# Jobs of the first DFT stage in fours instead of pairs, in a spectral-mixing kernel on eight cores

## The edit

The `s1` jobs of the next block are taken in fours, ahead of `s2` 0, `l1` 2, `l1` 4 and behind `l2` 5, where they were taken in pairs ahead of `s2` 0, `l1` 1, 2, 3, 4, 5 and `l2` 4, the last pair between `t` 4 and `i1` 2. The transposes `t` 0 and `t` 1, which stood together ahead of `l2` 4, now stand ahead of `l2` 4 and ahead of `l2` 5, in all four blocks.

```diff
 MLP_ORDER = (("s2", 0), ("s2", 1), ("l1", 0), ("s2", 2), ("l1", 1), ("l2", 0), ("s2", 3),
              ("l1", 2), ("s2", 4), ("l2", 1), ("l1", 3), ("l2", 2), ("l1", 4), ("l2", 3), ("l1", 5),
-             ("t", 0), ("t", 1), ("l2", 4), ("l2", 5))
-S1_PAIR_BEFORE = (("s2", 0), ("l1", 1), ("l1", 2), ("l1", 3), ("l1", 4), ("l1", 5), ("l2", 4))
+             ("t", 0), ("l2", 4), ("t", 1), ("l2", 5))
+S1_FOUR_BEFORE = (("s2", 0), ("l1", 2), ("l1", 4))
...
-            if (stage, j) in S1_PAIR_BEFORE:
-                jobs += some_s1(2)
+            if (stage, j) in S1_FOUR_BEFORE:
+                jobs += some_s1(4)
             jobs.append((stage, j, cb))
...
         if cb < last:
+            jobs += some_s1(4)
             jobs += [("i1", 0, cb), ("i1", 1, cb), ("t", 2, cb), ("t", 3, cb), ("t", 4, cb)]
             jobs += some_s1(S1_JOBS) + [("i1", 2, cb)] + (last_rows_back(cb) if cb < last - 1 else [])
```

## The program it belongs to

```python
# x: (4, 512, 128, 128) f32; 8 channel groups of 64; w*, b*: complex weights of two layers per group
Z = rfft2(x, axes=(-2, -1), norm='ortho')            # (4, 512, 128, 65)
hr, hi = complex_linear(Zr, Zi, w1, b1)              # per mode, 64 x 64 in each group
hr, hi = gelu(hr), gelu(hi)
yr, yi = complex_linear(hr, hi, w2, b2)
yr, yi = softshrink(yr, 0.01), softshrink(yi, 0.01)
Z_out = where(mode in [:64, :33], y, Z)
y = irfft2(Z_out, s=(128, 128), norm='ortho')
out = x + einsum('oc,bchw->bohw', fuse_w, y)         # 512 x 512 channel mix
```

## The kernel as it stood

| | |
|---|---|
| time, median of 3 runs | 487.21 us (486.32 to 503.0) |
| the profiled execution: time, span of its slowest core | 487.14 us, 485.4 us |
| TensorE matmul busy | 448.0 us, 92% |
| VectorE busy, ScalarE busy | 292.4 us (60%), 191.2 us (39%) |
| 44 to 104 us (block 0): TensorE, VectorE, ScalarE busy | 58.12, 33.72, 37.79 of 60 us |
| 104 to 164 us (block 1): the same | 58.12, 33.58, 37.02 of 60 us |
| 164 to 224 us (block 2): the same | 58.26, 35.35, 37.05 of 60 us |
| 224 to 270 us (block 3): the same | 40.34, 30.45, 30.92 of 46 us |

### One profiled run, no edit

One profiled execution on the slowest core, in us unless ns is written; L12 is line 12 of the kernel. 1 busy time (PEld: TensorE's weight loads), 2 busy tenths in 40 slices (PEclk: granted clock), 3 DMA queues, 4 the chain that ended last, 5 costly groups with the idle time before them and its releaser, 6 DMA issues.

```text
span 485.4 us, 9811 instructions; the slowest of 8 cores (480.9 to 485.4 us)
## 1 busy us (share of the span) xinstructions
PE 448.0 (92%) x3992; PEld 365.7 (75%) x3992; DVE 292.4 (60%) x594; ACT 191.2 (39%) x368; POOL 93.2 (19%) x93
## 2 busy tenths in 40 slices
PE   2569999899998999989996889999999999999996
PEld 2569888578785887758763568888888888888885
DVE  0222356743567445684588487777777777777762
ACT  1122567735677456774696222221222122112210
POOL 2000000100001000000020154334433443344330
PEclk9997999999999999999999999999999999999999
DMA  7999148895455945867214479777777776765113
GB/s 205 325 342 322 57 146 256 291 290 197 150 214 198 337 184 168 274 259 259 59 49 174 101 232 286 270 241 245 251 261 258 235 255 219 241 218 221 72 59 130
DMA packets 49563, 103.76 MB, mean 214 GB/s; under 512 B 3056, under 2 KB 35824, under 8 KB 41584
## 3 DMA queue, kind: packets, MB, share of 16 engines
q1 hardware_dynamic: 49072, 102.08, 62.8%
q0 software_dynamic: 448, 1.06, 0.9%
HBM read 69.58 MB, written 33.55 MB: 212 GB/s over the span
## 4 chain that ended last, share of the span: by engine, by line
PE 77%; DVE 9%; DMA 6%; ACT 3%; issue 3%; POOL 1%; SPq 1%; DVEq 0%; POOLq 0%
PE ps L379 12%; PE ps L381 12%; PE ps L380 12%; PE ps L429 10%; PE ps L404 10%; PE ps L415 6%; PE ps L417 6%; PE ps L373 6%; DMA xbuf<-xw 6%; PE ps L463 3%; DVE E_lo L616 2%; ACT shrunk L533 2%; DVE modes L606 2%; PE ps L437 1%; DVE V L631 1%
## 5 line engine op out<-in xcount | busy, mean ns | idle before, releaser
L379 PE MATMUL ps<-u_hi,fuse_hi 128*128 128x512 f32 x256 | 101.0, 395 | 2.9 <-POOL u_lo L698 1.9
L380 PE MATMUL ps<-u_lo,fuse_hi 128*128 128x512 f32 x256 | 100.8, 394 | 0.0
L381 PE MATMUL ps<-u_hi,fuse_lo 128*128 128x512 f32 x256 | 100.7, 394 | 0.0
L404 PE MATMUL ps<-cst,xbuf 128*64 128x66 f32 x2048 | 73.3, 234 | 20.0 <-DMA xbuf<-xw 15.9
L404 PEld LDWEIGHTS ps<-cst,xbuf 128*64 128x64 f32 x2048 | 68.5, 147 | 28.0 <-issue 21.8
L698 POOL TENSOR_TENSOR u_lo<-fuse_raw,u_hi 128x512 fp32r<-128x512 f32 x32 | 41.7, 1305 | 108.6 <-ACT u_hi L498 96.0
L379 PEld LDWEIGHTS ps<-u_hi,fuse_hi 128*128 128x128 f32 x256 | 48.2, 188 | 12.1 <-issue 2.5
L381 PEld LDWEIGHTS ps<-u_hi,fuse_lo 128*128 128x128 f32 x256 | 48.2, 188 | 10.8
L380 PEld LDWEIGHTS ps<-u_lo,fuse_hi 128*128 128x128 f32 x256 | 48.2, 188 | 8.4
L498 ACT ACTIVATE u_hi<-modes 128x512 fp32r<-128x512 f32 x32 | 20.2, 632 | 87.0 <-DVE modes L593 87.0
L698 POOL TENSOR_TENSOR u_lo<-modes,u_hi 128x512 fp32r<-128x512 f32 x32 | 41.2, 1288 | 67.3 <-ACT u_hi L498 52.6
(11 more groups left out here) (49 smaller groups left out, 519.8 us busy)
## 6 DMA issues: line engine op xcount, KB each, us to landing
xbuf<-xw SPq DMA_DIRECT2D x31, 1024.0 KB, 8.5
et<-spill SPq DMA_DIRECT2D x64, 256.0 KB, 5.2
xbuf<-xp SPq DMA_DIRECT2D x16, 1024.0 KB, 9.1
out<-ot_even SPq DMA_DIRECT2D x8, 1024.0 KB, 6.9
spill<-E_hi SPq DMA_DIRECT2D x14, 512.0 KB, 4.5
spill<-E_lo SPq DMA_DIRECT2D x14, 512.0 KB, 4.7
out<-modes SPq DMA_DIRECT2D x7, 1024.0 KB, 7.0
xbuf<-xw SPq DMA_DIRECT2D x2, 512.0 KB, 8.0
```

What stands on the lines that cost most here:

```text
L379: mm(mix_out(o), w_hi, u_hi[m % 2][:, k, :], start=(k == 0), stop=False)
L380: mm(mix_out(o), w_hi, u_lo[m % 2][:, k, :], start=False, stop=False)
L381: return mm(mix_out(o), w_lo, u_hi[m % 2][:, k, :], start=False, stop=(k == CB - 1))
L404: last = mm(bank(n, i // 4)[h0:h0 + H // 2, (i % 4) * SN:(i % 4 + 1) * SN], xc[:, q % XB, c0 + i, h0:h0 + H // 2], f_w, start=True, stop=True)
```

## Expected

TensorE was taken to set the pace, almost never idle, in the three blocks with next-block first-stage jobs. Their +6 us plus 1 in the last block made +7; a little less was taken: 493.5 us, range 487.5 to 498.5.

## On the chip

Slower: a run takes 4.2% more time than it did.

The changed kernel takes 508.52 us (median of 4; 505.57 to 560.9) against 488.39 us for the kernel before (median of 4, one run more than in the table before the change). The ratio is 1.0424, 95% interval 1.0385 to 1.0462: slower by about 20 us. The profiled execution took 508.97 us, its slowest core 507.2 us. In some runs part of the cores have a lower granted clock all the way through: the ratios leave such runs out, and where every run of a kernel was of that kind, its dies (four cores each) without such cores are compared by the median span of their cores, which is 501.8 to 505.7 us in the changed kernel and 483.3 and 482.8 us in the kernel before.

A forecast was written before the change was run, and what follows sets the result against it.

The forecast's parts named there:

- +7 us: Whole kernel: +6 us for three blocks plus 1 us in the last block; the forecast took a little less.
- Switches between first-stage and network jobs: In the three blocks carrying next-block first-stage jobs: a switch costs 0.19 us; four fewer give back 0.8 us a block.
- the 1.08 us wait of the transposes: End of a block: four first-stage jobs behind the last network job cover the transposes' 1.08 us wait for its result.
- The gap that lies open behind the transposes: Between transposes and third inverse job: no jobs left there, so about 2.3 us more of the gap lies open.
- A wait of 1.6 us on the third of the four first-stage jobs: Its PSUM slot waits for the second transpose's copies, which end behind the fifth network job's on VectorE; 1.6 us, estimated.
- The net of +2.0 us a block: Three blocks with next-block first-stage jobs: -0.8 - 1.1 + 2.3 + 1.6 = +2.0 us a block, +6 for three.
- V later by 1.8 us: Last block, first inverse job: V comes a subtraction pair (1.8 us) later in VectorE's order, of which 1 is counted.
- At the start, 0 to 2 us: Kernel start: two more jobs are wanted early from a stream of loads that is just in time; 0 to 2 us.
- part of the lag may be absorbed: Whole kernel: the reason given for taking a little less than the sum of +7 us.

## Review

### Why the prediction was wrong

The prediction was 493.5 us (487.5 to 498.5), slower by less than 2%; 508.5 us was measured. The direction was right. The size was not: +7 us were summed and about 6 forecast, and 20 came.

The main cause is that the change takes the last two first-stage jobs (`s1`) of a block out of the place between the last transpose and the third inverse job. TensorE then waits 3.4 us there for V, the transposed modes, which ScalarE and VectorE copy out of PSUM no faster than before, and on most cores its clock falls to half behind the wait: eight matmul records that took 3.67 us take 5.37. Opening that gap alone, in the kernel before, cost 8 us (ratio 1.0164). Filling it again in the changed kernel gave back some 12 of the 20 us (dies of four cores with a median span of 490.2 to 492.5 us, against 501.8 to 505.7). With the gap filled and the first two transposes put together again, the fours alone remain, and the ratio is 1.0036. The second cause is the spread of the first two transposes: in the last block V is ready later, the first inverse job waits 3.5 us and not 1.3, and six of eight cores run at half clock behind that too. Putting these transposes together again, with the gap left open, gave back 4 to 7 us.

Point by point:

- Switches between first-stage and network jobs, four fewer, 0.8 us a block, and the 1.08 us wait of the transposes: both were saved. The switches gave more than forecast, some 1.3 us a block by difference. But the fours brought a wait of 0.76 us that was not foreseen: the network job behind a four needs a PSUM slot that VectorE, busy with an earlier network job, has not yet emptied.
- The gap that lies open behind the transposes, 2.3 us more a block: held in kind, and a little small. The idle time behind the transposes went from 0.65 us in two parts to 3.4 in one, 2.7 more.
- A wait of 1.6 us on the third of the four first-stage jobs, since the second transpose is copied behind a network job: 1.65 us measured. It can't be summed freely, though: with the transposes together it fell to 0.32 and the next job waited 1.21 us instead.
- The net of +2.0 us a block: this is the step that failed. It put every job behind a wait at full clock, without a reason for that. The second block took 64.52 us in place of 59.89 on the profiled cores, +4.63: idle time of TensorE from 1.73 us to 6.00, plus 1.70 us because the third and fourth inverse jobs took 5.37 us in place of 3.67, less the 1.3 us of the switches. With three extra matmuls in the wait these jobs took 3.67 us on all eight cores, though V came no earlier, that block took 1.70 us less, and the kernel's ratio fell from 1.0424 to 1.0276: some 7 us of the 20 are the clock. The 0.76 us wait and one of 0.23 us ahead of the first inverse job were missing from the net as well.
- The trace of before had the warning. In its last block the third inverse job waited 3.10 us for V and took 5.37 us behind it; that length was not compared with the 3.67 us of the other blocks.
- In the last block, V later by 1.8 us, of which 1 was counted: mis-sized. The block took 57.5 us in place of 51.4. The first inverse job's wait grew by 2.25 us (3.54 against 1.29), more than the whole 1.8, and the half clock behind it added 3.1 us. Most of the rest is the clock again: behind the wait at the end of the block before, the last block's first job took 4.56 us from its start to that of the next, in place of 3.57.
- At the start, 0 to 2 us, of which the sum of +7 counted nothing: that term should not have been nothing. On the profiled cores it was 3.5 us, of which 2.0 is work moved ahead. Averaged over the eight cores of an execution, the six kernels with a four at the start come to the second stage of the first block at 43.9 to 46.0 us and the two with a pair at 40.3 and 41.3, some 2 us beyond the work moved ahead.
- That part of the lag may be absorbed, for which the forecast was taken below the sum: nothing was absorbed. TensorE sets the pace in these blocks, and in the second block every wait and every slower matmul is found again in its length.

The Trainium skill, in "TensorE: Matmul & The Clock Gate", section "What's actually happening", calls the slower rate the default state and says that "activity releases the throttle". The trace agrees: in the last block of the changed kernel, behind 3.6 us in which TensorE was busy for 0.06 us, the granted clock was 0.53, and with extra matmuls in the wait the same jobs ran at full speed on all eight cores.

### What to carry to other kernels

A few jobs of another stage that stand in a latency gap can be worth more than their own length: two of 2.0 us, put back, took 4.0 us off a block (64.5 to 60.5), since they cover the wait and keep TensorE's clock up for the jobs behind it. Before moving such filler, look at what releases the job behind it. Price the wait that opens as the wait plus the lost clock behind it, read from a place of the same trace that already has such a wait (here 3.10 us, and 5.37 us in place of 3.67 behind it). To test a clock effect, fill the wait with matmuls that end before the input comes: three of 0.88 us gave some 7 us back, and six, which outlasted the wait, gave nothing.

### What the runs showed of the hardware

The fall of the clock is not certain after a wait of this length. In the changed kernel's profiled execution the third inverse job waited 3.36 or 3.37 us for V in blocks 0 and 1 on all eight cores; on 13 of these 16 occasions it and the job behind it took longer than 3.67 us (5.21 to 5.37), on three they took 3.67. Core 0 (block 0) and core 5 (block 3, where the first inverse job waits 3.55 us and keeps its clock, and the third waits 3.37 and does not):

```profile
100.61 3.67 PE L464 MATMUL ps<-V,cst 128*128 128x512 f32 x8 [3.36 <-DVE V L633]
```

```profile
273.47 3.67 PE L464 MATMUL ps<-V,cst 128*128 128x512 f32 x8 [3.55 <-DVE V L633]
282.48 6.73 PE L464 MATMUL ps<-V,cst 128*128 128x512 f32 x8 [3.37 <-DVE V L633]
```

In the kernel before, the one such wait, 3.09 to 3.10 us in block 3, cost clock on seven of eight cores, and behind waits of 0.28 us every one of these jobs kept its clock. With the gap alone opened, block 3's first inverse job waited 1.28 to 1.29 us and kept its full clock on all eight cores. With three extra matmuls in the waits, every job behind a filled wait kept its clock on all eight cores, and the one wait left unfilled (3.36 us) cost clock on six of them. Why one core loses clock behind such a wait and another does not, in the same execution and the same order of jobs, stays open. It is one reason why cores of one execution differ (500.4 to 507.2 us in the changed kernel), beside their different starts (44.0 to 47.6 us to `s2` of block 0).
